# One more of six chunks in the high and low form, with part of the low form made by DMA

**Profile.** The page is one execution under the profiler, slowest core; times in us unless marked ns, Lnnn a source line. Parts: engine busy times, 40 slices in busy tenths (PEclk is TensorE's granted clock), DMA queues, the critical chain, the costliest instruction groups (busy, mean ns, idle before and its releaser), DMA issues.

```text
span 1224.2 us, 22298 instructions
## 1 busy us (share of the span) xinstructions
PE 1211.8 (99%) x9124; PEld 916.4 (75%) x9124; DVE 1095.1 (89%) x689; ACT 1016.8 (83%) x1093; POOL 508.4 (42%) x400
## 2 busy tenths in 40 slices
PE   8999999999999999999999999999999999999999
PEld 6777777777777777777777777777777777777766
DVE  6998899999989999999999989999999989999953
ACT  5888898888898889888898888888889888998762
POOL 8874533343443354343353343443353443342000
DMA  3000000000000000000000000000000000000000
GB/s 95 25 24 17 18 12 14 14 18 14 17 18 14 14 18 16 14 18 14 14 20 14 14 18 10 21 18 13 16 18 14 16 18 12 16 18 10 1 1 1
DMA packets 10638, 20.78 MB, mean 17 GB/s; under 512 B 5029, under 2 KB 5802, under 8 KB 10538
## 3 DMA queue, kind: packets, MB, share of 16 engines
q0 software_dynamic: 8448, 17.32, 5.4%
q1 hardware_dynamic: 1946, 2.05, 0.5%
q10 hardware_dynamic: 144, 0.00, 0.0%
HBM read 19.34 MB, written 0.00 MB: 16 GB/s over the span
## 4 chain that ended last, share of the span: by engine, by line
PE 92%; ACT 5%; issue 1%; DVE 1%; DMA 0%; POOL 0%; ACTq 0%; DVEq 0%
PE main_psum L625 24%; PE scores_psum L664 19%; PE main_psum L615 15%; PE main_psum L617 12%; PE main_psum L616 12%; PE main_psum L681 4%; ACT fm L478 3%; PE main_psum L695 2%; PE main_psum L762 2%; ACT high L486 1%; DVE low L355 1%; ACT normed L536 1%; PE scores_psum L681 0%; DMA emb<-table,index 0%; DVE x L348 0%
## 5 line engine op out<-in xcount | busy, mean ns | idle before, releaser
L478 ACT ACTIVATE fm<-main_psum,attn_bias 128x1056 f32<-128x1056 f32 x512 | 581.6, 1139 | 158.5 <-PE main_psum L617 155.7
L252 POOL DMA_INDIRECT emb<-table,index x256 | 389.4, 1521 | 563.3 <-PE main_psum L681 502.3
L348 DVE TENSOR_TENSOR x<-fields 128x2112 f32<-128x2112 f32 (+1 forms) x257 | 601.8, 2343 | 0.7 <-ACT fields L502 0.6
L355 DVE TENSOR_TENSOR low<-x,high 128x1408 fp32r<-128x1408 f32 x254 | 412.0, 1622 | 89.7 <-ACT high L486 89.5
L615 PE MATMUL main_psum<-high,attn_w_high 128*128 128x352 f32 x1016 | 413.5, 407 | 7.2 <-ACT fm L478 5.9
L625 PE MATMUL main_psum<-x,attn_w 128*128 128x352 f32 x1028 | 355.3, 468 | 0.1
L486 ACT ACTIVATE high<-x 128x1408 fp32r<-128x1408 f32 x254 | 349.7, 1377 | 2.4 <-DVE x L348 2.4
L617 PE MATMUL main_psum<-low,attn_w_high 128*128 128x352 f32 x1016 | 328.4, 323 | 0.0
L616 PE MATMUL main_psum<-high,attn_w_low 128*128 128x352 f32 x1016 | 327.7, 323 | 0.0
L615 PEld LDWEIGHTS main_psum<-high,attn_w_high 128*128 128x128 f32 x1016 | 191.1, 188 | 95.9 <-ACT fm L478 36.0
L664 PE MATMUL scores_psum<-fm,gnn_col 128*32 128x264 f32 x4096 | 254.4, 389 | 0.0
(11 more groups left out here) (66 smaller groups left out, 334.6 us busy)
## 6 DMA issues: line engine op xcount, KB each, us to landing
emb<-table,index POOLq DMA_INDIRECT x256, 3.1
w<-w_top SPq DMA_DIRECT2D x1, 768.0 KB, 4.7
gnn<-gnn_t SPq DMA_DIRECT2D x1, 512.0 KB, 3.3
w<-w_top SPq DMA_DIRECT2D x1, 512.0 KB, 5.6
weighted<-ids_cols SPq DMA_DIRECT2D x1, 132.0 KB, 2.3
last_emb<-table,index POOLq DMA_INDIRECT x8, 4.1
attn_w<-attn_w_t SPq DMA_DIRECT2D x1, 64.0 KB, 2.0
out<-result SPq DMA_DIRECT2D x4, 0.9 KB
```

What stands on the lines that cost most here:

```text
L252: nc.gpsimd.indirect_dma_start(out=emb[:, n % EMB_RING, v, :], out_offset=None, in_=table, in_offset=bass.IndirectOffsetOnAxis(ap=index[:, ...
L348: nc.vector.tensor_tensor(to.rearrange("p (g k i) -> p g k i", g=rows, k=SHIFTS), left, right, ALU.mult).then_inc(product_ready, 1)
L355: nc.vector.tensor_tensor(low[:, s % SPLIT_RING, :], x[:, s % X_RING, PLAIN:2 * HALF], high[:, s % SPLIT_RING, :].bitcast(fp32), ALU.subtr ...
L478: nc.scalar.activation(fm[:, s % FM_RING, HALF * part:HALF * (part + 1)].rearrange("p (c n) -> p c n", c=3), main_psum[:, at:at + 3, 0:CHU ...
```

**Old kernel.**

| | before |
|---|---|
| time, median of 3 runs | 1226.04 us (1225.9 to 1226.29) |
| profiled execution, its own time | 1225.99 us |
| profiled execution, span of the trace | 1224.2 us |
| TensorE (PE) busy | 1211.8 us, 99% |
| VectorE (DVE) busy | 1095.1 us, 89% |
| ScalarE (ACT) busy | 1016.8 us, 83% |
| GpSimd (POOL) busy | 508.4 us, 42% |
| chain that ended last, by engine | PE 92%, ACT 5%, issue 1%, DVE 1% |
| `fm` ReLUs on ScalarE | 581.6 us |
| `high` on ScalarE, 254 of 1408 columns | 349.7 us |
| `x` products on VectorE, 2112 columns | 601.8 us |
| `low` on VectorE, 254 of 1408 columns | 412.0 us |
| `diag` fills on ScalarE | 38.6 us |
| gathers issued on GpSimd, 256 | 389.4 us |

**Task.**

```python
e = stack([tbl_f[ids[:, f]] for f in range(33)], axis=1)         # 1024 x 33 x 128
row, col = np.triu_indices(33, k=1)                              # 528 pairs of fields
inner = e[:, row] * e[:, col]                                    # 1024 x 528 x 128
fm = relu(einsum('bpd,ad->bpa', inner, attn_W) + attn_b)
scores = einsum('ba,bpa->bp', r_gnn_feature, fm)
attn = softmax(scores, axis=1)
attn_output = einsum('bp,bpd->bd', attn, inner) * 100.0
h = concatenate([r_gnn_feature, attn_output, r_gnn_feature], axis=1)
h = relu(h @ W_top1 + b_top1)
h = relu(h @ W_top2 + b_top2)
y = h @ W_top3                                                   # 1024 x 1
```

**Patch.** Five of the six chunks of a set are split instead of four. Of the 1760 split columns the first 1056 (chunks 1 to 3) get their low parts from VectorE as before. For the last 704 (chunks 4 and 5) SyncE starts a DMA that copies `x` into `low`, and GpSimd then starts an accumulating DMA that adds `high` to it. `high` is now stored negated, so that the addition is a subtraction, and the weights of the two products with it are negated too. VectorE makes the high parts of the last chunk in even sets and of the last two in odd sets; ScalarE makes the rest. `diag` shrinks to 16 of the 32 sets of a tile and is filled in quarters by DMAs of SyncE, but for the last tile, where VectorE and ScalarE fill it. GpSimd issues one gather a set, ten sets ahead, instead of four a block. Before `product(s)` overwrites `x`, VectorE also waits for the copy of the set that was there.

```diff
-    PLAIN = 2 * CHUNK
+    PLAIN = CHUNK
     SPLIT = 2 * HALF - PLAIN
+    BY_DVE = SPLIT - 2 * CHUNK
     X_RING, SPLIT_RING, FM_RING = 3, 3, 3
     FIELD_RING, EMB_RING, EMB_SEMS = 12, 13, 4
-    GATHER_AHEAD = 3
     WHOLE = 2
     WARM_UP, WARM_BETWEEN = 16, 4
...
     LANE = (BATCH - P) // GROUPS
-    DIAG_FIRST = 2 * BSETS
-    DIAG_PIECES = 2 * GROUPS
+    DIAG_RING, DIAG_PART = 4 * BSETS, 2 * BSETS
+    DIAG_PARTS = TSETS // DIAG_PART
     with ExitStack() as ctx:
...
         normed_t = sb("normed_t", [P, TSETS, FIELDS])
-        diag = sb("diag", [P, TSETS, GROUPS, FIELDS])
+        diag = sb("diag", [P, DIAG_RING, GROUPS, FIELDS])
...
-        attn_w_low = sb("attn_w_low", [P, GNN], fp32r)
+        minus_w_high = sb("minus_w_high", [P, GNN], fp32r)
+        minus_w_low = sb("minus_w_low", [P, GNN], fp32r)
         attn_bias = sb("attn_bias", [P, 1])
...
             return s - WHOLE + 1
+
+        def by_act(s):
+
+            return SPLIT - (2 if s % 2 else 1) * CHUNK
+
+        def split_uses(s):
+
+            return len(range(WHOLE + (s - WHOLE) % SPLIT_RING, s + 1, SPLIT_RING))
...
             sp.dma_start(gnn[:, :], gnn_t).then_inc(gnn_loaded, 16)
+
+            def copy_end(s):
+
+                sp.wait_ge(product_ready, formed(s))
+                if s >= SPLIT_RING + WHOLE:
+                    sp.wait_ge(main_done, 2 * (s - SPLIT_RING) + 2)
+                sp.dma_start(low[:, s % SPLIT_RING, BY_DVE:SPLIT].bitcast(fp32),
+                             x[:, s % X_RING, PLAIN + BY_DVE:2 * HALF]).then_inc(end_copied[s % SPLIT_RING], 16)
+
+            def fill_diag(T, part):
+
+                sp.wait_ge(weights_turned, T + 1)
+                wait(sp, final_filled, TBLOCKS * T + 2 * (part - 1))
+                for g in range(GROUPS):
+                    q, at = slice(TSETS * g, TSETS * (g + 1)), DIAG_PART * (part % 2)
+                    sp.dma_start(diag[q, at:at + DIAG_PART, g, :],
+                                 normed_t[q, DIAG_PART * part:DIAG_PART * (part + 1), :]).then_inc(
+                                     diag_filled[part % 2], 16)
+
+            for s in range(WHOLE, 2 * BSETS):
+                copy_end(s)
             block_landed(sp, 1)
             sp.dma_start(w1[:, :, :], w_top1.rearrange("(k p) n -> p k n", p=P)).then_inc(tower_loaded, 16)
             sp.dma_start(w2[:, :, :], w_top2.rearrange("(k p) n -> p k n", p=P)).then_inc(tower_loaded, 16)
             sp.dma_start(w3[:, :], w_top3).then_inc(tower_loaded, 16)
             sp.dma_start(b1[:, :], b_top1).then_inc(tower_loaded, 16)
             sp.dma_start(b2[:, :], b_top2).then_inc(tower_loaded, 16)
+            for s in range(2 * BSETS, SETS):
+                copy_end(s)
+                T, t = s // TSETS - 1, s % TSETS
+                if T >= 0 and t == 6:
+                    fill_diag(T, 0)
+                elif T >= 0 and t > DIAG_PART and t % DIAG_PART == 1:
+                    fill_diag(T, t // DIAG_PART)
             flat = out.rearrange("b o -> o b")
             sp.wait_ge(layer_copied, TOWER_JOBS.index(lanes[0]) + 1)
...
+
+            def end_remainder(s):
+
+                pool.wait_ge(end_copied[s % SPLIT_RING], 16 * split_uses(s))
+                pool.wait_ge(end_high_made, split(s))
+                if by_act(s) > BY_DVE:
+                    pool.wait_ge(high_made, split(s))
+                nc.gpsimd.dma_start(out=low[:, s % SPLIT_RING, BY_DVE:SPLIT].bitcast(fp32),
+                                    in_=high[:, s % SPLIT_RING, BY_DVE:SPLIT].bitcast(fp32),
+                                    accum_op=ALU.add).then_inc(end_made[s % SPLIT_RING], 16)
...
-            set_columns(1)
-            nc.gpsimd.memset(weights[:, :], 0.0).then_inc(cleared, 1)
-            nc.gpsimd.memset(normed[:, :, :], 0.0).then_inc(cleared, 1)
...
+                    set_columns((s + 2) // BSETS)
+
+                for ahead in (2 * s + 4, 2 * s + 5) if s < WHOLE + BSETS else (s + 10,):
+                    n = ahead // BSETS
+                    if n < BLOCKS:
+
+                        wait(pool, final_filled, n - EMB_RING + 1)
+                        gather_set(ahead, gathered[n % EMB_SEMS])
+                if s % TSETS == 2 * BSETS and s // TSETS + 1 < TILES:
+                    gather_last(s // TSETS + 1)
+                if s == 3 * BSETS:
+                    nc.gpsimd.memset(weights[:, :], 0.0).then_inc(cleared, 1)
+                elif s == 4 * BSETS:
+                    nc.gpsimd.memset(normed[:, :, :], 0.0).then_inc(cleared, 1)
+                elif s == 5 * BSETS:
+                    nc.gpsimd.memset(diag[:, :, :, :], 0.0).then_inc(cleared, 1)
         @block.vector
         def _(dve):
...
+                        dve.wait_ge(end_copied[(s - X_RING) % SPLIT_RING], 16 * split_uses(s - X_RING))
                 row = FIELD_RING * BROWS * WRAPPED
                 start = ((n % FIELD_RING) * BROWS + GROUPS * v) * WRAPPED
...
+            def end_high(s):
+                if s >= SPLIT_RING + WHOLE:
+                    dve.wait_ge(main_done, 2 * (s - SPLIT_RING) + 2)
+                dve.wait_ge(product_ready, formed(s))
+                nc.vector.tensor_scalar(high[:, s % SPLIT_RING, by_act(s):SPLIT], x[:, s % X_RING, PLAIN + by_act(s):2 * HALF],
+                                        -1.0, None, ALU.mult).then_inc(end_high_made, 1)
+
             def remainder(s):
                 dve.wait_ge(high_made, split(s))
                 if s >= SPLIT_RING + WHOLE:
                     dve.wait_ge(main_done, 2 * (s - SPLIT_RING) + 2)
-                nc.vector.tensor_tensor(low[:, s % SPLIT_RING, :], x[:, s % X_RING, PLAIN:2 * HALF],
-                                        high[:, s % SPLIT_RING, :].bitcast(fp32), ALU.subtract).then_inc(low_made, 1)
+                nc.vector.tensor_tensor(low[:, s % SPLIT_RING, 0:BY_DVE], x[:, s % X_RING, PLAIN:PLAIN + BY_DVE],
+                                        high[:, s % SPLIT_RING, 0:BY_DVE].bitcast(fp32), ALU.add).then_inc(
+                                            low_made, 1)
...
+                    end_high(e + 2)
                 if e > 2:
                     remainder(e + 1)
                 m = side_within(e)
@@ -428,6 +493,8 @@
                     product(e + 3)
                 if e + 2 < SETS:
                     remainder(e + 2)
+                if e + 3 < SETS:
+                    end_high(e + 3)
                 if e == 0:
                     remainder(3)
...
                     act.wait_ge(main_done, 2 * (s - SPLIT_RING) + 2)
-                nc.scalar.activation(high[:, s % SPLIT_RING, :], x[:, s % X_RING, PLAIN:2 * HALF], ACT.Copy).then_inc(
-                    high_made, 1)
+                nc.scalar.activation(high[:, s % SPLIT_RING, 0:by_act(s)], x[:, s % X_RING, PLAIN:PLAIN + by_act(s)],
+                                     ACT.Copy, scale=-1.0).then_inc(high_made, 1)
...
-            def fill_diag(T, g, sets):
-
-                act.wait_ge(weights_turned, T + 1)
-                wait(act, final_filled, TBLOCKS * T)
-                q = slice(TSETS * g, TSETS * (g + 1))
-                nc.scalar.activation(diag[q, sets, g, :], normed_t[q, sets, :], ACT.Copy).then_inc(diag_ready, 1)
-
-            def diag_pieces(e):
-
-                T, t = e // TSETS - 1, e % TSETS - BSETS
-                if T < 0 or t < 0:
-                    return
-                if t < BSETS:
-                    for g in (t, t + 1):
-                        fill_diag(T, g, slice(0, DIAG_FIRST))
-                elif t < BSETS + 2 * GROUPS:
-                    fill_diag(T, (t - BSETS) // 2, slice(DIAG_FIRST, TSETS))
+            def fill_diag(part, g):
+
+                act.wait_ge(weights_turned, TILES)
+                act.wait_ge(final_filled, TBLOCKS * (TILES - 1) + 2 * (part - 1))
+                q, at = slice(TSETS * g, TSETS * (g + 1)), DIAG_PART * (part % 2)
+                nc.scalar.activation(diag[q, at:at + DIAG_PART, g, :],
+                                     normed_t[q, DIAG_PART * part:DIAG_PART * (part + 1), :], ACT.Copy).then_inc(
+                                         diag_ready, 1)
             def exponentials(T):
...
             def passes(s, c, to):
                 cols = slice(CHUNK * c - PLAIN, CHUNK * (c + 1) - PLAIN)
                 h, l = high[:, s % SPLIT_RING, cols], low[:, s % SPLIT_RING, cols]
-                nc.tensor.matmul(to, attn_w_high[:, :], h, start=True, stop=False)
-                nc.tensor.matmul(to, attn_w_low[:, :], h, start=False, stop=False)
+                nc.tensor.matmul(to, minus_w_high[:, :], h, start=True, stop=False)
+                nc.tensor.matmul(to, minus_w_low[:, :], h, start=False, stop=False)
                 return nc.tensor.matmul(to, attn_w_high[:, :], l, start=False, stop=True)
             def main_a(s):
...
-                whole = 3 if s < WHOLE else 2
+                whole = 3 if s < WHOLE else 1
                 for c in range(whole):
```

(58 more changed lines are left out.)

**Outcome.** The edit hardly moved the run time (-0.43%).

The changed kernel takes 1221.05 us (median of 6 runs, 1218.4 to 1221.91) beside 1225.93 us for the kernel before: a ratio of 0.9957, 95% interval 0.9946 to 0.9967. It is faster by 4.9 us, where 20 had been forecast. The profiled execution took 1218.4 us, with a span of 1216.6 us; it is the fastest of the six, so its trace shows some 3 us less of the loss than a median run has.

The account below looks back on a forecast made before the run. The prediction took TensorE as the bound, busy 1211.8 of 1224.2 us: 1226 less 28 saved gives 1198, plus 8 for waits gives 1206 us, range 1193 to 1250.

Parts of the forecast that it names:

- A plain chunk costs 0.595 us and a split one 0.48, so 28 us go and 1198 us are left: On TensorE: splitting one more chunk saves about 0.11 us a set, 28 us over 254 sets, from 1226 to 1198.
- VectorE fits, with little slack; 8 us for waits: On VectorE: remainder returns 93 us, new high parts cost 142, total about 1144 of 1198 us; 8 us added for waits.
- ScalarE's ReLUs hold TensorE no more than before: On ScalarE: about 30 us of conversions and most of 38.6 us of diagonal fills go, so ReLUs delay TensorE no more.
- Copy 3 us, accumulation 4 to 5 us, 7 to 8 us together, 2 to 3 us to spare: DMA chain for the last chunks: 7 to 8 us against some 13 between ring-slot uses; late high parts leave 2 to 3.
- The way to end slower: the accumulation takes 2 us longer or queues behind gathers: On GpSimd's accumulating DMA: TensorE waits about 0.2 us a set beyond its saving, about 1249 us; chance of slower 0.32.

**Why the prediction was right on TensorE and wrong on the DMA chain.**

The main cause first: the change saves TensorE about 26 us, where 28 had been forecast, and loses 21.3 us of them to the chain that makes the low part of the last two chunks (copy by SyncE, accumulating DMA by GpSimd), whose latency is about as long as the time that the kernel has for it. With the accumulating DMA alone left out the kernel took 1199.74 us, against 1221.05 with it and 1225.93 before. Nor need the accumulation cost that much: with every accumulation kept, but a copy of 4 columns instead of 704 ahead of it, the diagonal fills on ScalarE and the weights of the dense layers loaded later, it took 1204.50 us.

- *A plain chunk costs 0.595 us and a split one 0.48, so 28 us go and 1198 us are left.* Right: the same distances stand in the trace after, and without the accumulation the time is 1199.74 us.
- *VectorE fits, with little slack; 8 us for waits.* VectorE fitted: it was busy 1104.2 us, not 1144, since the high parts took 112.7 us instead of 142. The remainder gave back 93.5 us (412.0 less 318.5), as forecast, though 352 of 1408 columns at 1622 ns would be 0.41 us a set and 103 us, not the 0.37 and 93 of the sum. With it as busy (1103.2 us) but no accumulation, TensorE waited only for ReLUs, 3.9 us from 100 us on. The 8 us were the allowance for all waits, and they are the term that was too small: the chain alone cost 21.3.
- *ScalarE's ReLUs hold TensorE no more than before.* Right: 4.6 us of waits, where there had been 5.9. The conversions on ScalarE fell by 37.4 us, not 30. ScalarE had so much room that giving it the diagonal fills back cost nothing there.
- *Copy 3 us, accumulation 4 to 5 us, 7 to 8 us together, 2 to 3 us to spare.* The typical lengths were right: a median of 4.1 us for an accumulation (with the fills off SyncE), and 3.1 us for a copy; and the median accumulation landed 2.4 us before TensorE needed it (these two worked out from the trace). The failed step is taking the lengths and the spare time as one fixed sum for all sets, and leaving out the queues. In a late chain of the changed kernel a copy landed after 6.0 us, and with the fills on ScalarE and the weights late an accumulation took 6.6. And the time from a product's end to TensorE's need is 9.6 us in the last set of each block of four, beside 11.0 to 12.4 in the others. TensorE waits where this uses up the spare time: 13 waits after 100 us in the profiled run, 10 us together with what modelled ends hide (worked out from the distances between starts of matmuls in the timeline). Nine are in last sets of blocks, at or behind a set with fills, and 4, in the sets after a gather of the last field, have an accumulation that GpSimd starts 2.8 to 3.8 us after its inputs are ready.
- *The start* was not in the sum at all. In the first 100 us GpSimd starts its gathers two a set for the first sets, and SyncE loads the dense layers' weights in front of a copy. TensorE was busy 78.96 us of the 88 from 12 to 100 us, against 85.02 without the accumulation. Loading those weights later brought 3.5 us of that back in the profiled run; the time was 1218.73 us, a gain of 2.3 us that by itself is hardly outside the spread.
- *The way to end slower: the accumulation takes 2 us longer or queues behind gathers.* This was the mechanism that acted, but in some sets and not in all, so that it ate most of the gain and did not pass it. Its figure of 1249 us is 1198 plus 0.2 us for each of 254 sets; 0.2 us a set beyond what is saved, as that step is worded, would be about 1277 (1226 and 51).

How sharp the edge is was shown from both sides, with fills on ScalarE and weights late (1213.60 us): a copy of 4 columns in place of 704 gave 1204.50 us, and two such copies in a row 1222.97 us. The first shows that bytes count, since copy and accumulation still land once each; the second that one landing more costs 18.5 us at the same small size. The Trainium skill, "DMA: Bandwidth & Descriptors", section "Anatomy of one DMA", gives a DMA from GpSimd a fixed part of about 2.0 us that does not shrink with its size. No run here has a small DMA from GpSimd. For copies that SyncE issued the traces agree that a small one is far from free, but its time is not constant: the second of two 2 KB copies, which waits for the first, was issued 1.67 us after it in some sets, and 3.48 us after it in the late chain.

Two things are left open. GpSimd's order was not changed in any run, so its part is only read from the trace (the 4 waits after gathers of the last field, 2.6 of 6.2 us), and what makes single landings late beside the copies' bytes is not shown. And 1.5 of the 6.2 us of steady waits went with the fills in single profiled runs, while that figure moved between 4.7 and 9.8 us among the kernels with the full copy; the 3.9 us that the fills' move gained in the times are surer.

**What to carry to other kernels.**

Work moved from a busy engine to DMA was paid here in latency: the two queues together kept the 16 DMA engines busy for 71% of the span, and yet TensorE waited for landings. Before counting the gain, add up the chain of landings from producer to consumer, with the queue of each issuing engine in it, and compare the slowest landings, not the median ones, with the time that the ring gives. Where they meet, a transfer issued ahead on the same queue (fills, loads, gathers) costs the bound engine directly, and one landing less in the chain can be worth more than fewer bytes: here 18.5 us (1222.97 to 1204.50) beside 9.1 us (1213.60 to 1204.50). The spare time is not the same for every set either; the shortest counts.

**What the runs showed of the hardware.**

An accumulating DMA held the DMA engines somewhat over twice as long as a plain copy of the same bytes. With 17.32 MB of gathers alone (the accumulation left out) the software queue took 4.4% of the 16 engines, and with 91.57 MB of accumulation more 47.2%, of nearly the same span; the copies, of 89.96 MB, took their queue from 2.7 to 21.2%, as the full copy and the one of 4 columns show:

```profile
q1 hardware_dynamic: 38602, 93.62, 21.2%
```

```profile
q1 hardware_dynamic: 38602, 3.66, 2.7%
```

That is some 43 against 18.5 points for about 90 MB. VectorE's multiplication by a constant, one input, ran at 343 ns for 352 columns at the fastest, while its two-input addition took 1254 ns for 1056; the mean over calls of 352 and 704 columns was 444 ns. And starting a gather on GpSimd took 1521 ns in the mean before, 1741 ns after the change, and 1667 ns after it with the accumulation left out; so two thirds of the slowing is not due to accumulations in its queue, and no run shows what it is due to.
